# Transposes grouped by eight in the deformable-convolution loop, and the FFN scale set up on GpSimd

## The diff under test

TensorE now works by half units: both groups' transposes (eight), then any `offset_turn` and `prepare`, then the two `sample` groups, each with its `project` blocks. ScalarE makes the two high parts and then reads the `y` blocks; VectorE makes the two low parts and then the low parts of `y`. The scale and bias (`nrm`) are set up by one reciprocal on VectorE ahead of the loop and five operations on GpSimd behind the product of unit 1. The scaling of the second weights, still on VectorE, moves from unit 0 to unit 3.

```diff
+            def norms():
+                vecs = vec_s[:, 0:2 * 5, :].rearrange("p (q v) e -> p q v e", v=5)
+                rows = nrm[:, 0:6, :].rearrange("p (q r) e -> p q r e", r=3)
+                pool.wait_ge(s_vec, 16)
+                pool.wait_ge(nrm_rec, 1)
+                nc.gpsimd.tensor_tensor(rows[:, :, 1, :], vecs[:, :, G1, :], nrm[:, 9:11, :], ALU.mult).then_inc(nrm_set, 1)
...
+                nc.gpsimd.tensor_scalar(nrm[:, 6, :], nrm[:, 5, :], -1.0, None, ALU.mult).then_inc(nrm_set, 1)
...
+                if u == 1:
+                    norms()
                 if u in WFF_UNITS:
                     weights(WFF_UNITS.index(u))
...
             for u in range(UNITS + 1):
-                for g in range(4):
-                    if u < UNITS:
-                        if u == 0 and g == 3:
-                            offset_conv(2, range(TAPS))
-                        turn(u, g)
-                    if u:
-                        sample(u - 1, g)
-                    if u == 1 and g == 1:
+                for half in ((0, 1), (2, 3)):
+                    for g in half:
+                        if u < UNITS:
+                            if u == 0 and g == 3:
+                                offset_conv(2, range(TAPS))
+                            turn(u, g)
+                    if u == 1 and half[0] == 0:
                         offset_turn(2)
-                    for m in y_blocks(u, g):
-                        project(m)
-                    if u in PREP and g == 0:
+                    if u in PREP and half[0] == 0:
                         prepare(PREP.index(u))
+                    for g in half:
+                        if u:
+                            sample(u - 1, g)
+                        for m in y_blocks(u, g):
+                            project(m)
...
+            dve.wait_ge(prep_sd, 1)
+            nc.vector.reciprocal(nrm[:, 9:11, :], nrm[:, 0:6, :].rearrange("p (q r) e -> p q r e", r=3)[:, :, 0, :]).then_inc(nrm_rec, 1)
...
             def prepare(step):
-                if step == 0:
...
-                    dve.wait_ge(s_w2, 16)
-                    for e in range(E):
-                        w = w2t_f[:, e * P:(e + 1) * P]
-                        last = nc.vector.tensor_scalar(w, w, nrm[:, 4, e:e + 1], None, ALU.mult)
-                    last.then_inc(prep_a, 1)
-                    then_next(nc.vector.tensor_scalar(nrm[:, 6, :], nrm[:, 5, :], -1.0, None, ALU.mult))
-                elif step < 3:
+                if step < 3:
...
+            def scale_w2():
+                dve.wait_ge(s_w2, 16)
+                dve.wait_ge(nrm_set, 5)
+                for e in range(E):
+                    w = w2t_f[:, e * P:(e + 1) * P]
+                    last = nc.vector.tensor_scalar(w, w, nrm[:, 4, e:e + 1], None, ALU.mult)
+                last.then_inc(prep_a, 1)
...
+                if u == W2_SCALE and half[0] == 0: # W2_SCALE = 3; VectorE, behind the low parts of groups 0 and 1
+                    scale_w2()
```

More of the change, by code:

```diff
@@ L111 @@
 PREP = [6, 9, 12, 15, 18, 21, 24, 27]
+W2_SCALE = 3
 Y_AFTER = [[], [0, 1, 2, 3], [0, 1, 2, 3]]
@@ L189, in build @@
         vec_s = sb("vec_s", [P, NVEC, E])
-        nrm = sb("nrm", [P, 10, E])
+        nrm = sb("nrm", [P, 11, E])
         w1h, w1l = sb("w1h", [P, E * P], F32R), sb("w1l", [P, E * P], F32R)
@@ L260, in build @@
         prep_t, prep_v, prep_a, prep_sd, prep_read = (sem(n) for n in ("prep_t", "prep_v", "prep_a", "prep_sd", "prep_read"))
+        nrm_set, nrm_rec = sem("nrm_set"), sem("nrm_rec")
         sp_pool, t_done, sq_hi, sq_lo, y_done, y_hi, y_lo, s_part, s_done, conv_read, conv_c, conv_done = (
@@ L351, in image_lo @@
                                         ALU.subtract).then_inc(xl_done, 1)
+            def norms():
[4 more added lines that the diff above has]
+                nc.gpsimd.tensor_tensor(rows[:, :, 1, :], vecs[:, :, G1, :], nrm[:, 9:11, :], ALU.mult).then_inc(nrm_set, 1)
+                nc.gpsimd.tensor_tensor(nrm[:, 7:9, :], vecs[:, :, B1, :], vecs[:, :, M1, :], ALU.subtract).then_inc(nrm_set, 1)
+                pool.wait_ge(nrm_set, 2)
+                nc.gpsimd.tensor_tensor(nrm[:, 7:9, :], nrm[:, 7:9, :], rows[:, :, 1, :], ALU.mult).then_inc(nrm_set, 1)
+                pool.wait_ge(nrm_set, 3)
+                nc.gpsimd.tensor_tensor(rows[:, :, 2, :], nrm[:, 7:9, :], vecs[:, :, BE1, :], ALU.add).then_inc(nrm_set, 1)
+                pool.wait_ge(nrm_set, 4)
+                nc.gpsimd.tensor_scalar(nrm[:, 6, :], nrm[:, 5, :], -1.0, None, ALU.mult).then_inc(nrm_set, 1)
             pool.wait_ge(s_wconv, 16)
@@ L512, in prepare @@
                     pe.wait_ge(s_rt, 7 * 16)
+                    pe.wait_ge(nrm_set, 5)
                     for e in range(E):
@@ L936, in _ @@
                 b, k = divmod(u, TAPS)
[L937 to L944, removed]
+                if k == TAPS - 3 and b + 1 < B:
+                    image_hi(b + 1)
+                for half in ((0, 1), (2, 3)):
+                    if u == 2 and half[0] == 0:
                         dve.wait_ge(off_read, B)
@@ L947, in _ @@
                                                 apply_absolute_value=True).then_inc(far_max, 1)
[L948 to L954, removed]
+                    for g in half:
+                        if u and k == 0 and g == 2:
+                            sums_kept(b - 1)
+                        n = 4 * u + g
+                        dve.wait_ge(sq_hi, n + 1)
+                        part = slice(g * GROUP, (g + 1) * GROUP)
+                        nc.vector.tensor_tensor(s_ql[:, u % 2, part], bank[n % 3][:, :], f32(s_qh[:, u % 2, part]),
+                                                ALU.subtract).then_inc(sq_lo, 1)
+                    if u == 1 and half[0] == 0:
                         offsets(2)
-                    for m in y_blocks(u, g):
-                        y_low(m)
-                    if u in PREP and g == 1:
+                    for g in half:
+                        for m in y_blocks(u, g):
+                            y_low(m)
+                    if u in PREP and half[0] == 0:
                         prepare(PREP.index(u) + 1)
[L960 to L963, removed]
+                    if u == W2_SCALE and half[0] == 0:
+                        scale_w2()
+                    for g in half:
+                        if b and k == 1 and g < GPI:
+                            sums(b - 1, g)
+                        if b and k == 1 and g >= GPI:
+                            statistics(b - 1, g - GPI)
             dve.wait_ge(far_set, 1)
@@ L1227, in _ @@
             for u in range(UNITS + 1):
[L1228 to L1235, removed]
+                for half in ((0, 1), (2, 3)):
+                    for g in half:
+                        if u < UNITS:
+                            act.wait_ge(t_done, 4 * u + g + 1)
+                            if u >= 2:
+                                act.wait_ge(s_done, u - 1)
+                            if u == 0 and g == 3:
+                                offsets_out(2)
+                            nc.scalar.copy(s_qh[:, u % 2, g * GROUP:(g + 1) * GROUP], bank[(4 * u + g) % 3][:, :]).then_inc(sq_hi, 1)
+                    for g in half:
                         for m in y_blocks(u, g):
@@ L1238, in _ @@
                         at = ACT_TENTS[u // 3 % 3]
-                        if g in at and u % 3 == 0 and u // 3 + 1 < SETS:
+                        if u < UNITS and g in at and u % 3 == 0 and u // 3 + 1 < SETS:
                             tents(u // 3 + 1, at.index(g))
-                    if u and u % TAPS == 0 and g >= 2:
-                        image_sums(u // TAPS - 1, g - 2)
+                        if u and u % TAPS == 0 and g >= 2:
+                            image_sums(u // TAPS - 1, g - 2)
             act.wait_ge(bn_agg, 1)
```

## The program it belongs to

```python
x = x + _L0_conv_ref(_ln_c(x), w_off, b_off, w_conv, gamma, beta)
...
sampled = _bilinear_gather(x, py, px)
out = jnp.einsum('bckhw,ock->bohw', sampled, wk)
...
h = jnp.einsum('bfd,edh->bfeh', x, W1) + b1
h = jax.nn.relu(g1 * (h - m1) * rsqrt(v1 + BN_EPS) + be1)
h = jnp.einsum('bfeh,ehk->bfek', h, W2) + b2
h = jax.nn.relu(g2 * (h - m2) * rsqrt(v2 + BN_EPS) + be2)
y = jnp.einsum('bfeh,ehd->bfed', h, Wo) + bo
```

## Baseline

| what | before |
|---|---|
| median of three runs | 458.82 us |
| the profiled execution, its own time | 456.82 us |
| its span in the profile | 455.0 us |
| TensorE busy over the span | 429.6 us (94%) |
| VectorE, GpSimd, ScalarE busy | 322.9, 267.3, 260.7 us |
| TensorE busy from 72 to 100 us | 25.75 of 28 us |
| TensorE busy from 140 to 180 us | 39.90 of 40 us |
| TensorE busy from 220 to 260 us | 40.00 of 40 us |

### Its profile

The page is one execution under the profiler, slowest core; times in us unless marked ns, Lnnn a source line. Parts: engine busy times, 40 slices in busy tenths (PEclk is TensorE's granted clock), DMA queues, the critical chain, the costliest instruction groups (busy, mean ns, idle before and its releaser), DMA issues.

```text
span 455.0 us, 7863 instructions
## 1 busy us (share of the span) xinstructions
PE 429.6 (94%) x2820; PEld 369.8 (81%) x2820; DVE 322.9 (71%) x659; ACT 260.7 (57%) x474; POOL 267.3 (59%) x160
## 2 busy tenths in 40 slices
PE   6999899898999999999999958879999999999996
PEld 5775799798999999999999958655677877878774
DVE  4788867979778797767877657655666666666665
ACT  2374475575666666656766547735555555555552
POOL 2462578777768867676675606603456556655653
PEclk9999999999999999989999997869999999999999
DMA  7700000000000000000000050000000000000001
GB/s 246 204 1 1 1 1 2 1 0 1 2 1 1 1 3 0 1 1 0 2 1 1 0 187 0 3 0 1 0 23 1 24 23 0 23 4 19 23 1 46
DMA packets 8229, 9.74 MB, mean 21 GB/s; under 512 B 1516, under 2 KB 5612, under 8 KB 8196
## 3 DMA queue, kind: packets, MB, share of 16 engines
q1 hardware_dynamic: 8196, 9.29, 6.5%
HBM read 7.19 MB, written 2.10 MB: 20 GB/s over the span
## 4 chain that ended last, share of the span: by engine, by line
PE 81%; DVE 7%; issue 5%; ACT 2%; POOL 1%; DMA 1%; SPq 1%; DVEq 0%; POOLq 0%; ACTq 0%
PE bank L575 21%; PE bank L420 13%; PE bank L552 13%; PE bank L422 13%; PE bank L421 12%; PE bank L464 3%; PE bank L437 2%; DMA xs<-in_x 1%; DVE s_ql L952 1%; PE bank L447 1%; PE bank L704 1%; DVE nrm L863 1%; PE bank L507 1%; PE bank L684 1%; DVE conv L873 1%
## 5 line engine op out<-in xcount | busy, mean ns | idle before, releaser
L286 POOL TENSOR_TENSOR s_p<-hat 128x2048 f32<-128x2048 f32 x36 | 131.4, 3651 | 74.9 <-PE bank L552 67.6
L406 POOL TENSOR_TENSOR h2l<-h2f,h2h 128x512 fp32r<-128x512 f32 x63 | 81.5, 1295 | 73.2 <-ACT h2h L1285 73.1
L952 DVE TENSOR_TENSOR s_ql<-bank,s_qh 128x512 fp32r<-128x512 f32 x144 | 98.0, 688 | 21.1 <-ACT s_qh L1235 21.0
L1235 ACT CAST s_qh<-bank 128x512 fp32r<-128x512 f32 x144 | 84.4, 587 | 22.9 <-PE bank L552 22.8
L575 PE MATMUL bank<-s_qh,yh 128*128 128x256 f32 x288 | 93.1, 323 | 2.9 <-DVE offs L815 1.5
L552 PE MATMUL bank<-ident,s_p 128*128 128x128 f32 x576 | 86.5, 273 | 3.0 <-DVE s_ql L952 3.0
L575 PE MATMUL bank<-s_qh,yl 128*128 128x256 f32 x288 | 81.9, 284 | 0.0
L575 PE MATMUL bank<-s_ql,yh 128*128 128x256 f32 x288 | 81.6, 283 | 0.0
L1183 ACT CAST yh<-bank 128x384 fp32r<-128x384 f32 x96 | 46.1, 481 | 59.4 <-PE bank L422 59.1
L1089 DVE SCALAR_TENSOR_TENSOR h2f<-bank,nrm,wbc 128x512 f32<-128x512 f32 x64 | 47.9, 750 | 42.0 <-PE bank L422 40.2
L926 DVE TENSOR_TENSOR yl<-bank,yh 128x384 fp32r<-128x384 f32 x96 | 53.2, 556 | 32.5 <-ACT yh L1183 31.5
(11 more groups left out here) (151 smaller groups left out, 721.2 us busy)
## 6 DMA issues: line engine op xcount, KB each, us to landing
xs<-in_x SPq DMA_DIRECT2D x8, 256.0 KB, 4.9
xs<-in_x SPq DMA_DIRECT2D x4, 512.0 KB, 3.9
out<-xs SPq DMA_DIRECT2D x7, 256.0 KB, 2.0
wconv_s<-in_w_conv SPq DMA_DIRECT2D x1, 576.0 KB, 5.9
conv<-in_w SPq DMA_DIRECT2D x1, 512.0 KB, 6.8
conv<-in_w2t SPq DMA_DIRECT2D x1, 512.0 KB, 8.2
conv<-in_wo SPq DMA_DIRECT2D x1, 512.0 KB, 8.7
out<-xs SPq DMA_DIRECT2D x2, 128.0 KB, 1.9
```

Source lines behind the costliest of these rows:

```text
L286: return eng.tensor_tensor(s_p[:, u % 2, bands, :, :], h[:, :, 0:WIN].unsqueeze(3).to_broadcast([P, n, WIN, W]), h[:, :, WIN:HAT].unsqueez ...
L406: nc.gpsimd.tensor_tensor(h2l[:, e % 4, :], h2f[:, e % 4, :], f32(h2h[:, e % 4, :]), ALU.subtract).then_inc(h2_done, 1)
L952: nc.vector.tensor_tensor(s_ql[:, u % 2, part], bank[n % 3][:, :], f32(s_qh[:, u % 2, part]), ALU.subtract).then_inc(sq_lo, 1)
L1235: nc.scalar.copy(s_qh[:, u % 2, g * GROUP:(g + 1) * GROUP], bank[(4 * u + g) % 3][:, :]).then_inc(sq_hi, 1)
```

## Timing with the edit

Slower: a run takes 2.6% more time than it did.

The changed kernel took 469.94 us (median of 10 runs, 466.3 to 470.68) against 458.66 us for the kernel before, which was run again beside it (median of 10). The ratio is 1.0255, with a 95% interval of 1.022 to 1.0289: slower by 2.5%, or 11.3 us. The profiled execution took 472.28 us, with a span of 470.5 us.

What follows compares the result with a forecast made beforehand. The prediction took TensorE to bound the convolution loop, with its work unchanged; 458.8 us + 2 (grouping) - 2.3 (set-up) + 3 (scaling of the second weights) gave about 461 us, range 452 to 467 us.

Steps and rivals of the forecast that it cites:

- The loop is bound by TensorE, so only its own work and its few waits count.: Convolution loop, 140 to 180 us: TensorE busy 39.90 of 40 us; only shorter TensorE work or fewer waits pay.
- Grouping eight transposes costs 0.06 us for each half unit, +2 us in all.: One place in the old kernel: eight transposes 0.94 us against 0.88 us; 4 us over 72 half units, half counted.
- the saving of a switch for each half unit: First sample matmul after each turn pays a switch; half of 144 go, w2 scaling fits a GpSimd gap: about 453 us.
- The set-up leaves unit 0, so the waits of unit 1 go, -2.3 us.: Set-up in unit 0 ends in a 3.66 us VectorE operation; TensorE's idle 0.74 + 1.52 us after it goes.
- The scaling of the second weights meets a product in unit 3, and TensorE idles about 3 us.: VectorE scaling, 1.66 us undisturbed, meets GpSimd's product after unit 3's last transpose; VectorE away some 5 us, TensorE may idle 3.
- The sum was taken to be complete.: Whole kernel: 458.8 + 2 - 2.3 + 3, about 461 us, from grouping, set-up and scaling of the second weights.
- The hold: Set-up in unit 0: a 128x8 operation takes 3.66 us, about one GpSimd product, as if VectorE waited it out.
- The other reading, that eight transposes in a row starve the three banks: Rival B of the experiments, loop: three banks have too little slack whatever VectorE does; additions moved ahead would give 467 to 470 us.

Runs made afterwards that it cites:

- pairing alone: Changed kernel with order by half units kept, set-up of scale and bias and scaling of second weights back on VectorE in unit 0: 465.48 us, 1.022 of the kernel before.

## Review

### Why the prediction was wrong

The forecast was 461 us, no change beyond 2%; the measured time was 469.94 us against 458.66 us before, slower by 2.5%.

The main cause of the loss: in units 10, 19 and 28 VectorE's additions of the sums kept from the image before now start in the same moment as GpSimd's product of row and column weights, 3.79 us long (at 112.13 and 112.12 us in unit 10), and wait it out. Two additions take 3.94 us instead of 0.48 us, TensorE idles 2.5 us for a PSUM bank in each of these three units, and behind two of these waits its clock falls to the lower level for a while. With those additions alone moved ahead of the low parts of y, and everything else as changed, the kernel took 458.28 us, 1.0062 (1.002 to 1.0104) of the time before.

Step by step:

- *The loop is bound by TensorE, so only its own work and its few waits count.* Right; the whole difference of the two profiles, 15.5 us, lies in its waits (+9.3 us) and in its clock (+6.2 us). The medians differ by 11.3 us; if the waits are the same in every execution, that leaves the clock some 2 us there, an estimate.
- *Grouping eight transposes costs 0.06 us for each half unit, +2 us in all.* Wrong, though small: eight take 0.87 us in the changed loop, twice the 0.44 us of four, so grouping costs nothing. By the same figures the saving of a switch for each half unit, named as the strongest way to a faster kernel, did not come either. The single place that the 0.06 us were read from was not typical.
- *The set-up leaves unit 0, so the waits of unit 1 go, -2.3 us.* The waits went, but the cause given was not the only one. With pairing alone, and the set-up still in unit 0, they were gone too: there its last small operation began 0.25 us ahead of GpSimd's product instead of just behind it, and took 0.16 us instead of 3.66 us.
- *The scaling of the second weights meets a product in unit 3, and TensorE idles about 3 us.* Right in mechanism and size: VectorE was away for 5.38 us, TensorE idled 3.29 us. The lower clock behind it was not in the sum; it cost about 1.7 us in the profiled execution (0.58 of full speed over 4 us).
- *The sum was taken to be complete.* This is the step that failed. The hold had been seen, priced and applied to one task, but the other VectorE tasks that the new order moves were not held against GpSimd's products: the additions of kept sums were put at nothing, without a reason. They go from behind one low part of y to behind both of the half unit, and the product starts when the half unit's transposes, moved forward, are done. So three waits of 2.5 us were missing, 7.5 us, and with them every slow stretch of the clock (four more than before in the profiled execution). Smaller terms were missing too: eight new waits of 0.29 us in the preparation of the FFN weights, 2.3 us, and an old wait of 1.3 us that went. With the 3.3 us of the scaling and the 2.3 us saved in unit 1 the waits come to +9.5 us, against +9.3 us in the profiles. The strongest way to the other side was sought among faster times, where the slower side was the open one.

The other reading, that eight transposes in a row starve the three banks, is left a small part at most: with the scaling of the second weights held for the same 5.4 us, TensorE waited 3.29 us in the paired order and 2.64 us in the old one. And with the additions and the scaling both moved into GpSimd's gaps, the paired order took 453.2 us, 0.9941 (0.99 to 0.9983) of the time before.

The Trainium skill, "SBUF — State Buffer", section "Who interferes with whom", states that VectorE and GpSimd share a pair of SBUF ports as an exclusive lock, and that whichever instruction issues first holds it throughout while the other blocks, where the VectorE instruction has two SBUF inputs (against a GpSimd instruction that reads SBUF) or a 2-port mode. This case's traces agree: additions with two SBUF inputs waited out the product, which reads SBUF (3.94 us for two), a scaling from SBUF to SBUF did too (5.38 us instead of 1.66 us for eight), while operations on a PSUM bank ran beside a product at 1.36 us for four. Whether the scaling ran in a 2-port mode no trace here shows.

### What to carry to other kernels

When the order of work changes, list for each queue every task that moves, not only those that the change is about. For each VectorE task that reads and writes SBUF alone, look up which GpSimd operation will be running when it starts: 0.48 us of work became 3.94 us by arriving 0.01 us late. Put such a task in front of the event that releases GpSimd's next long operation; here that was one move of three lines, worth 1.9%, or some 9 us. When a wait of TensorE is priced, leave room for what the clock may lose behind it: in the profiled execution four more slow stretches cost 6.2 us beside 9.3 us of waits.

### What was not expected of the hardware

The length of a wait did not alone decide whether the clock fell behind it. In the changed kernel it fell behind the waits of 1.96 us (at 87 us), 2.51 us and 2.50 us (at 177 and 241 us), and stayed at 1.00 behind one of 2.50 us (at 117 us). In the old order with the new set-up it stayed at full speed behind 2.64 us. The same wait had it both ways: with pairing alone the clock fell behind all three waits of 2.51 us, unit 10 included, and behind the old one of 1.96 us, while with the additions moved ahead it stayed up behind that same 1.96 us. And the kernel before shows one slow stretch, from 197 us, with TensorE busy for 3.99 of 4 us from 192 us on. What else decided was not tried.

The profile counts the time in which VectorE is held by GpSimd as VectorE's busy time. The six additions show 11.8 us of work in the changed kernel and 1.6 us in the kernel before, so a busy share can grow without more work.
